# Own tokens: Pool's bias behind both normalised tiles, a signal per half of the output projection, LoRA products of three tiles ahead of the last tile

### What does this kernel compute?

```python
x = x + attn_a(layernorm(x), ...)
x = x + ffn(layernorm(x), W_base, b_base, W_router, b_router, lora_A, lora_B)
x = x + attn_b(layernorm(x), ...)     # ends in: out @ Wo_w.T + Wo_b
x = x + ffn(layernorm(x), W_base, b_base, W_router, b_router, lora_A, lora_B)

def ffn(x, ...):
    base_out = einsum('bsd,od->bso', x, W_base) + b_base
    weights = sparsemax(einsum('bsd,ed->bse', x, W_router) + b_router)
    h = einsum('bsd,edr->bser', x, lora_A)
    return base_out + einsum('bser,bse,ero->bso', h, weights, lora_B)
```

### What was edited?

The completion signal of the output projection, raised once per token tile, is raised once per half, and VectorE waits for it ahead of each half's addition. Pool waits for both normalised tiles before it adds the base bias to the first. The LoRA products of the first three tiles stand between the third and the fourth base tile on TensorE, those of the fourth behind it.

```diff
--- before.py
+++ after.py
@@ -2462,7 +2462,7 @@
                     for m, (x, a) in enumerate(PRODUCTS):
                         mm = pe.matmul(out_bank(t, o), yt_own[x][:, t * P:(t + 1) * P], wo[a][:, o * HALF:(o + 1) * HALF],
                                        start=m == 0, stop=m == 2)
-                mm.then_inc(o_mm, 1)
+                    mm.then_inc(o_mm, 1)
             pe_idle(pe, banks[:, 7, :], 24)
             pe_norm_step(pe, OWN_NORM, 2, alone=True)
             pe_idle(pe, banks[:, 7, :], 4)
@@ -2480,12 +2480,18 @@
                                   start=c == 0 and m == 0, stop=False)
                 if i == 1:
                     pe_turn_weights(pe, 1, OT, banks[:, 3, :])
-            pe.wait_ge(f_hwlo, 2)
-            for i, (t, o) in enumerate(OWN_TILES):
-                for m, (x, a) in enumerate(PRODUCTS):
-                    mm = pe.matmul(banks[:, 4 + i, :], hw[x][:, t * P:(t + 1) * P], lb[a][:, o * HALF:(o + 1) * HALF],
-                                   start=False, stop=m == 2)
-                mm.then_inc(g_tile, 1)
+                if i >= 2:
+                    pe.wait_ge(f_hwlo, 2)
+                    for j in range(0 if i == 2 else i, i + 1):
+                        pe_own_lora(pe, j)
+
+        def pe_own_lora(pe, i):
+
+            t, o = OWN_TILES[i]
+            for m, (x, a) in enumerate(PRODUCTS):
+                mm = pe.matmul(banks[:, 4 + i, :], hw[x][:, t * P:(t + 1) * P], lb[a][:, o * HALF:(o + 1) * HALF],
+                               start=False, stop=m == 2)
+            mm.then_inc(g_tile, 1)
 
         def act_own(act):
 
@@ -2499,9 +2505,9 @@
 
             for t in range(OT + 2):
                 if t < OT:
-                    dve.wait_ge(o_mm, t + 1)
                     dve.wait_ge(o_bias, t + 1)
                     for o in range(2):
+                        dve.wait_ge(o_mm, 2 * t + o + 1)
                         x = x_own[:, t, o * HALF:(o + 1) * HALF]
                         dve.tensor_tensor(x, out_bank(t, o), x, ALU.add).then_inc(o_add, 1)
                     dve.wait_ge(o_add, 2 * t + 2)
@@ -2516,8 +2522,8 @@
 
         def pool_own(pool):
 
+            pool.wait_ge(ln_xn, TT * OWN_NORM + OT)
             for t in range(OT):
-                pool.wait_ge(ln_xn, TT * OWN_NORM + t + 1)
                 pool.tensor_tensor(x_own[:, t, :], x_own[:, t, :], bias_row[:], ALU.add).then_inc(g_bias, 1)
 
         def sp_own(sp):
```

### Where does the old version spend its time?

One profiled execution on the slowest core, in us unless ns is written; L12 is line 12 of the kernel. 1 busy time (PEld: TensorE's weight loads), 2 busy tenths in 40 slices (PEclk: granted clock), 3 DMA queues, 4 the chain that ended last, 5 costly groups with the idle time before them and its releaser, 6 DMA issues.

```text
span 1050.5 us, 15309 instructions; the slowest of 8 cores (1043.8 to 1050.5 us)
## 1 busy us (share of the span) xinstructions
PE 995.8 (95%) x4928; PEld 766.3 (73%) x4928; DVE 729.9 (69%) x1721; ACT 567.6 (54%) x1174; POOL 465.8 (44%) x582
## 2 busy tenths in 40 slices
PE   7998999999999999999999976999999999998888
PEld 3767777777777777777777644678876888876656
DVE  5667878878878878878788888724774247727761
ACT  5425777777777777777777766752022011217610
POOL 6243646647637647547467567632240000014310
PEclk9999999999999999999999988999999999998999
DMA  8051233432433442442443564038102021125001
GB/s 262 22 130 43 73 81 93 112 98 68 118 91 87 117 100 75 99 101 81 113 97 88 137 167 130 11 96 280 43 1 80 1 95 67 60 68 138 32 1 40
DMA packets 39357, 94.45 MB, mean 90 GB/s; under 512 B 13390, under 2 KB 14446, under 8 KB 39278
## 3 DMA queue, kind: packets, MB, share of 16 engines
q1 hardware_dynamic: 37790, 91.17, 31.3%
q10 hardware_dynamic: 432, 1.18, 0.5%
q0 software_dynamic: 1056, 1.13, 0.4%
HBM read 47.09 MB, written 10.44 MB: 55 GB/s over the span
## 4 chain that ended last, share of the span: by engine, by line
PE 79%; DVE 9%; issue 3%; DMA 3%; ACT 2%; SPq 2%; POOL 2%; ACTq 0%; POOLq 0%; DVEq 0%
PE banks L965 21%; PE banks L2122 11%; PE banks L846 11%; PE banks L796 6%; PE banks L699 6%; PE banks L1572 4%; PE banks L2364 2%; PE banks L2479 2%; PE banks L1441 2%; PE banks L2443 2%; DMA wq_raw<-w_qkv_dram 2%; PE banks L992 1%; PE banks L2064 1%; PE banks L519 1%; DVE prob L822 1%
## 5 line engine op out<-in xcount | busy, mean ns | idle before, releaser
L806 ACT ACTIVATE banks<-banks 128x512 f32<-128x512 f32 (+3 forms) x384 | 184.0, 479 | 122.1 <-PE banks L796 120.1
L822 DVE TENSOR_TENSOR prob<-banks,prob 128x512 fp32r<-128x512 f32 (+3 forms) x384 | 210.8, 549 | 17.7 <-ACT prob L815 17.2
L782 POOL TENSOR_SCALAR_AFFINE_SELECT prob<-prob 128x256 fp32r<-128x256 f32 x256 | 112.8, 441 | 231.3 <-DVE prob L822 229.3
L846 PE MATMUL banks<-prob,vst 128*66 128x512 f32 (+3 forms) x768 | 202.6, 346 | 8.6 <-ACT y_out L861 8.4
L815 ACT CAST prob<-banks 128x512 fp32r<-128x512 f32 (+3 forms) x384 | 184.6, 481 | 8.6
L965 PE MATMUL banks<-xt_hi,w_keys_values 128*128 128x512 f32 x448 | 157.2, 399 | 0.0
L796 PE MATMUL banks<-qst,kst 98*128 98x512 f32 (+3 forms) x384 | 138.3, 360 | 12.2 <-DMA qst<-m_row_lo 6.4
L699 PE MATMUL banks<-kst,qst 96*128 96x512 f32 (+3 forms) x384 | 138.0, 360 | 4.8 <-DVE m_row_lo L720 2.6
L846 PEld LDWEIGHTS banks<-prob,vst 128*66 128x66 f32 x768 | 99.8, 139 | 58.2 <-issue 18.0
L747 DVE TENSOR_REDUCE m_part<-banks 128x1 f32<-128x512 f32 x112 | 77.3, 691 | 44.1 <-PE banks L699 43.7
L796 PEld LDWEIGHTS banks<-qst,kst 98*128 98x128 f32 x384 | 73.6, 192 | 41.3 <-DVE prob L822 13.7
(11 more groups left out here) (312 smaller groups left out, 2009.1 us busy)
## 6 DMA issues: line engine op xcount, KB each, us to landing
wq_raw<-w_qkv_dram SPq DMA_DIRECT2D x24, 512.0 KB, 4.0
X<-x_in_dram SPq DMA_DIRECT2D x8, 1024.0 KB, 9.1
qst<-srcq_hi SPq DMA_DIRECT2D x64, 128.0 KB, 2.3
kst<-srck_hi SPq DMA_DIRECT2D x58, 128.0 KB, 2.4
w_raw<-w_base_dram SPq DMA_DIRECT2D x12, 512.0 KB, 6.7
qst<-srcq_lo SPq DMA_DIRECT2D x32, 128.0 KB, 2.3
y<-y_out SPq DMA_DIRECT2D x64, 64.0 KB, 2.1
y_low<-y_out SPq DMA_DIRECT2D x64, 64.0 KB, 2.0
```

Source lines behind the costliest of these rows:

```text
L782: pool.affine_select(out=corner, in_=corner, compare_op=ALU.is_ge, fill=0.0, base=0, pattern=[[0, 2], [1, P]], channel_multiplier=-1).then ...
L806: act.activation(scores, scores, ACT.Exp, scale=SCALE_A).then_inc(SA.exp_done, 1)
L822: dve.tensor_tensor(prob[:, 1, u % HA.ring, 0:q1 - q0], main_bank(u)[:, 0:q1 - q0], raw(prob[:, 0, u % HA.ring, 0:q1 - q0]), ALU.subtract) ...
L846: mm = pe.matmul(y_bank_a[:, q0 - half * HALF:q1 - half * HALF], vst[:, kt, value_slot(g, j), :], prob[:, s, u % HA.ring, 0:q1 - q0], star ...
```

### How fast was the old version?

| what | value |
|---|---|
| time, median of 3 runs | 1052.27 us |
| profiled execution, its own time | 1052.27 us |
| its span, slowest core (all cores) | 1050.5 us (1043.8 to 1050.5) |
| PE busy | 995.8 us, 95% |
| DVE busy | 729.9 us, 69% |
| ACT busy | 567.6 us, 54% |
| POOL busy | 465.8 us, 44% |
| on the chain that ended last: PE L2479, four base tiles | 2% of the span |
| on the chain from 985 us on: DVE L2506, L398, L2515, L414 | 3.9% each of that stretch |

### What did the forecast say?

The last 50 us were taken as one dependent chain up to the logits, mostly on VectorE, with TensorE's base products behind it. Terms 0.64 + 1.98 + 0.2 = 2.8 us gave 1049.5 us, range 1048.2 to 1051.1.

### Faster or slower?

The edit hardly moved the run time (-0.25%).

Over 20 runs each the changed kernel took 1051.13 us (median, 1048.84 to 1167.14) and the kernel before 1053.49 us (1051.61 to 1132.82). The ratio of the two is 0.9975, 95% interval 0.9968 to 0.9983: 0.25%, some 2.6 us, less. (Two runs before and four after took over 1100 us, the four after with a granted clock of 0.81 to 0.85 on the cores of one die; the ratio leaves out all six, and without them the medians are 1053.05 and 1050.47 us.)

The account below looks back on a forecast made before the run.

Parts of the forecast that it names:

- Pool's addition: Layer norm of the tail: with Pool behind both tiles, L414's hold of 2.13 us goes, 1.98 us net.
- 0.15 given back at TensorE's filler products: Between the turns of the two tiles: TensorE's four filler products, 0.87 us, give back about 0.15 of 2.13 us.
- Pool would not slow the two subtractions: Both L429 subtractions: Pool's 4.7 us run beside them with no loss expected; one had taken 1.22 us beside Pool.
- Raising the signal of the output projection once per half: Output projection: first add starts near 1000.60 instead of 1001.29, removing about 0.64 us from the chain.
- moving the LoRA products of three tiles ahead of the last tile: End of the last feed-forward: only the last store gains, by leaving alone, 0.2 us, an estimate.
- the rest of this part: LoRA order at the end: TensorE's total is the same, and the last tile's products end where they did.
- TensorE's two stretches of 48 base products: Last feed-forward: 96 base products in two stretches of about 11 us, at full granted clock, keep their length.

### Why the prediction held, and which term missed

The main cause, shown: before the change, Pool's addition of the bias to tile 0 (128x1024, 2.36 us) began 0.03 us ahead of a VectorE instruction on 128x1 elements of tile 1's layer norm (L414, SCALAR_TENSOR_TENSOR with two SBUF operands), and VectorE was held until Pool was done: 2.35 us for an instruction that otherwise takes 0.22. With Pool's wait alone moved behind both normalised tiles that instruction took 0.22 us again and the tail became 1.93 us shorter. (The tail is the last 50 us, counted on each core from the end of the VectorE subtraction that makes `yt_own_lo`, the last input of the output projection; its times are means of eight cores.) The whole kernel with that edit came to 0.9974 (0.9959 to 0.9989) of its time, which agrees. So 1.93 of the 2.49 us that the tail gained in all are Pool's; the ratio of the whole change is 0.9975 (0.9968 to 0.9983).

Point by point:

- Pool's addition was sized at 1.98 us: 2.13 of the hold, less 0.15 given back at TensorE's filler products ahead of the turn of tile 1. Measured were 1.93 us at the end, with 0.17 given back. The mechanism was right: with Pool's addition cut in two instructions, the held instruction took 1.26 us and the next with two SBUF operands (L419, TENSOR_TENSOR, 128x1) 1.00 instead of 0.16; with Pool started 0.11 us behind L414, L414 took 0.22 us and L419 2.04. In both runs a TENSOR_SCALAR with one SBUF operand (L417, 128x1), run between them beside Pool, kept its 0.15 us.
- That Pool would not slow the two subtractions which make the low parts (L429, 128x1024) was right: beside 4.70 us of Pool they took 1.23 and 1.22 us, as before. The prediction argued from one that had begun 0.17 us ahead of a Pool addition, which leaves open what happens when Pool is first; now both began behind Pool, by 0.60 and 2.33 us. They read one operand from PSUM. This fits the Trainium skill, SBUF — State Buffer, section Who interferes with whom: a VectorE instruction with two inputs in SBUF contends with a GpSimd instruction that reads SBUF, for a port pair that one of them holds for its whole instruction, and one with at most one SBUF input does not, outside the two-port modes. The traces of this tail agree: two SBUF inputs held (L414, L419), one SBUF input of 128x1 free (L417), one SBUF and one PSUM input free (L429).
- Raising the signal of the output projection once per half was sized at 0.64 us. With it alone the first addition began 0.62 us earlier and the end came 0.60 us earlier: next to nothing of it is lost on the way.
- The term that missed is the last one: moving the LoRA products of three tiles ahead of the last tile was to gain 0.2 us, since the last store would leave alone. With this order alone changed, the last addition was done 47.40 us into the tail against 47.41, and the end came 3.56 us behind it against 3.48, so the term is -0.07 us, next to nothing, where +0.2 was given. The step supposed that the three stores just ahead slow the last one. They do not: with additions every 0.68 us the last of four stores took 2.9 to 3.2 us from issue to landing on the eight cores; with the others 6 us or more ahead it took 3.0 to 3.3. For the rest of this part the prediction was right that it moves nothing, since the last tile's products, addition and store stand behind all of TensorE's work in either order. TensorE's two stretches of 48 base products kept their length as forecast, 11.10 and 10.93 us before and after (the second now in two pieces of 5.49 and 5.44).

The three parts alone give 1.93 + 0.60 - 0.07 = 2.46 us, and together they gave 2.49: they add up, and the first two act on one chain, at different places. The forecast sum was 2.8 us. The median of 1051.13 us lies 1.6 us above the 1049.5 us forecast, at the very end of the stated range of 1048.2 to 1051.1. Of this, 1.2 us come from the kernel before, which was also slower in the longer series, 1053.49 instead of 1052.27 us; the other 0.4 us is the gain that is missing between the two medians, 2.4 us against 2.8.

Left open: whether the large TENSOR_SCALAR that normalises a tile (128x1024, 0.81 us, L423) is held by Pool too. In none of the kernels did a Pool instruction run beside it for more than 0.02 us. Whether the 0.06 to 0.08 us between the 3.48 us before and the 3.54 and 3.56 with the new LoRA order is an effect at all is not known either.

### What carries over to other kernels?

Compare the durations of one line at one shape. A VectorE instruction on 128x1 elements that takes microseconds in one place and 0.22 us in others, and ends within hundredths of a microsecond of a Pool instruction, is the sign of this hold; the profile shows it as busy time and not as waiting. If nothing waits for Pool's work, start it behind the last VectorE instruction of the chain that reads two SBUF operands. Starting it just behind the first of them, or cutting it in two, passed the hold on to the next, and either won about 0.24 us of 1.9. Bringing forward the work of all tiles but the last shortens nothing where the last tile's products, add and store already follow one another without a gap. An effect of 0.2% is read best from marks counted from an event inside the stage, on all cores, and then from a series for the whole.

### What did the runs show of the hardware that was not expected?

- The last 50 us of this kernel, counted from the end of the subtraction that makes `yt_own_lo`, repeat on eight cores within 0.06 us up to the low parts (`xo_lo` of tile 1 ready at 16.43 to 16.49 us before, 13.90 to 13.92 after), while the start of that tail lies anywhere from 992.8 to 999.5 us on the cores of one execution. So the spread between the cores of one execution comes from ahead of the tail.
- In the profiled execution before, the end of the span lay at 50.95 to 50.99 us of the tail on cores 0, 2, 4 and 6 and at 50.77 to 50.85 on cores 1, 3, 5 and 7; after, at 48.49 to 48.51 and at 48.28 to 48.34. The last additions do not show this step (47.37 to 47.46 us on all eight before); so it arises behind them, with the stores.
- A store of 256 KB took 2.9 to 3.3 us from issue to landing as the last one, alone or behind three others, and as a rule 2.0 to 2.2 us as one of the earlier ones.
- The same hold stands in the layer norm of the first feed-forward too, and the change leaves it there: on all eight cores, before and after, L414 takes 1.24 to 1.25 us there once, ending 0.01 us behind a Pool addition of 2.40 us that had begun 1.16 us ahead of it. The chain of waits runs over TensorE's products at that place, so no cost of it is shown. Core 0 before:

```profile
781.73 2.40 POOL L1896 TENSOR_TENSOR X<-X,bias_row 128x1024 f32<-128x1024 f32 x1 [3.94 <-DVE xn L423]
...
782.89 1.25 DVE L414 SCALAR_TENSOR_TENSOR rs<-rs 128x1 f32<-128x1 f32 x1
```
